# Chunk values right behind the turned weights, and the sum of their heads earlier on ScalarE and VectorE

**Trace summary.** The page is one execution under the profiler, slowest core; times in us unless marked ns, Lnnn a source line. Parts: engine busy times, 40 slices in busy tenths (PEclk is TensorE's granted clock), DMA queues, the critical chain, the costliest instruction groups (busy, mean ns, idle before and its releaser), DMA issues.

```text
span 462.1 us, 15177 instructions; the slowest of 8 cores (458.1 to 462.1 us)
## 1 busy us (share of the span) xinstructions
PE 432.3 (94%) x5826; PEld 363.8 (79%) x5826; DVE 415.0 (90%) x744; ACT 392.2 (85%) x834; POOL 330.0 (71%) x312
## 2 busy tenths in 40 slices
PE   2787999999999999999999999899999999999984
PEld 1466788888888888888888888788888878888873
DVE  4877999999999998999999999999999999999873
ACT  3468899889999989988988998879989978888864
POOL 4866988858877956977876888768788867467210
PEclk9998999999999999999999999999999999999997
DMA  6862100512120512220322120231311001310000
GB/s 164 264 200 77 42 24 20 162 48 70 56 60 21 160 49 69 56 58 18 113 96 70 56 58 19 62 126 40 107 43 34 26 25 30 117 44 22 17 7 18
DMA packets 15295, 31.73 MB, mean 69 GB/s; under 512 B 2220, under 2 KB 6264, under 8 KB 14584
## 3 DMA queue, kind: packets, MB, share of 16 engines
q1 hardware_dynamic: 15224, 30.76, 22.4%
HBM read 18.39 MB, written 0.56 MB: 41 GB/s over the span
## 4 chain that ended last, share of the span: by engine, by line
PE 56%; ACT 19%; DVE 15%; issue 7%; DMA 2%; SPq 0%; ACTq 0%; DVEq 0%
PE ps L314 9%; PE ps L327 7%; PE ps L341 6%; PE ps L302 6%; PE ps L598 6%; PE ps L304 5%; PE ps L303 5%; PE ps L351 4%; ACT qT L771 3%; DVE rprod L1165 3%; DVE ssq L1108 2%; PE ps L497 2%; ACT L878 2%; ACT sq L843 2%; ACT kT L780 2%
## 5 line engine op out<-in xcount | busy, mean ns | idle before, releaser
L1165 DVE TENSOR_TENSOR rprod<-ps,tab 128x1024 f32<-128x1024 f32 x96 | 117.0, 1220 | 11.9 <-PE ps L304 7.9
L1299 POOL TENSOR_TENSOR qs<-rprod 128x512 f32<-128x512 f32 x96 | 122.4, 1290 | 0.1
L1335 POOL TENSOR_TENSOR pr<-pr,rinv 128x512 f32<-128x512 f32 x48 | 50.1, 1043 | 99.8 <-DVE rinv L1103 99.8
L1315 POOL TENSOR_TENSOR qs<-qs,rr 128x512 f32<-128x512 f32 x96 | 98.1, 1043 | 5.5 <-ACT rr L761 5.0
L302 PE MATMUL ps<-wh,xl 128*128 128x512 f32 x144 | 66.8, 464 | 8.1 <-DVE cob L1228 3.6
L327 PEld LDWEIGHTS ps<-kT,qT 128*64 128x64 f32 x1536 | 49.5, 139 | 17.7 <-issue 14.2
L327 PE MATMUL ps<-kT,qT 128*64 128x64 f32 x1536 | 56.1, 227 | 3.5 <-ACT kT L780 3.4
L314 PE MATMUL ps<-con,qs 128*128 128x128 f32 x384 | 58.6, 276 | 0.4 <-DVE pt L1071 0.4
L1108 DVE TENSOR_REDUCE ssq<-sq 128x16 f32<-128x1024 f32 x48 | 58.3, 1214 | 0.7
L304 PE MATMUL ps<-wh,xh 128*128 128x512 f32 x144 | 58.2, 404 | 0.0
L303 PE MATMUL ps<-wl,xh 128*128 128x512 f32 x144 | 58.0, 403 | 0.0
(11 more groups left out here) (134 smaller groups left out, 965.4 us busy)
## 6 DMA issues: line engine op xcount, KB each, us to landing
vsh<-vnat SPq DMA_DIRECT2D x48, 192.0 KB, 2.4
raw<-in_Wqkv SPq DMA_DIRECT2D x5, 1536.0 KB, 9.4
wo<-in_Wo SPq DMA_DIRECT2D x6, 512.0 KB, 3.6
vsh<-vnat SPq DMA_DIRECT2D x36, 64.0 KB, 2.2
w<-in_W SPq DMA_DIRECT2D x6, 341.0 KB, 3.3
raw<-in_Wqkv SPq DMA_DIRECT2D x6, 256.0 KB, 7.6
w<-in_W SPq DMA_DIRECT2D x6, 192.0 KB, 2.6
rot<-in_rotary SPq DMA_DIRECT2D x1, 704.0 KB, 8.6
```

The lines of the kernel that those rows point to most:

```text
L1165: return nc.vector.tensor_tensor(prod[:, :, j, :].rearrange("p c (h d) -> p c h d", d=DH), ps[:, bank, :].rearrange("p (h d) -> p h d", d= ...
L1299: nc.gpsimd.tensor_tensor(qs[:, u % 2, j].rearrange("p (h s d) -> p h s d", s=2, d=HALF), prod[:, 0, j].rearrange("p (h s d) -> p h s d", ...
L1315: nc.gpsimd.tensor_tensor(q3, q3, rr[:, 8 * j:8 * j + 8].unsqueeze(2).broadcast_to([P, 8, DH]), ALU.mult).then_inc(ts["normed"], 1)
```

**Old kernel.**

- median of 3 runs: 466.4 us (465.77 to 466.81)
- profiled execution: 463.92 us, span 462.1 us on its slowest core (458.1 to 462.1)
- PE (TensorE matmul) busy: 432.3 us, 94%
- DVE (VectorE) busy: 415.0 us, 90%
- ACT (ScalarE) busy: 392.2 us, 85%
- POOL (GpSimd) busy: 330.0 us, 71%
- chain that ended last: PE 56%, ACT 19%, DVE 15%, issue 7%
- granted clock of TensorE, mean of core 0: 0.990

**Computes.**

```python
x = L0_attn_hidden_states                      # (8, 512, 128)
xn = _layernorm(x)
s = chunked_attention(xn)                      # 8 heads of 16, chunks of 12 tokens that see 24; relative positions, soft cap 50
g = silu(local_stack(xn))                      # DEPTH = 6 layers
x = x + s * g

# local_stack, per layer
x = attn_layer(shift_tokens(x), Wqkv[i], q_scale[i], k_scale[i], Wo[i]) + x   # 16 heads of 64, window 32, l2norm, rotary
x = ffn_layer(shift_tokens(x), ln_g[i], ln_b[i], W1[i], b1[i], W2[i], b2[i]) + x

# chunked attention, its end
attn = jax.nn.softmax(logits, axis=-1)
out = jnp.einsum('bhnck,bnkhd->bnchd', attn, v_ctx)
return out.reshape(B, nb * CHUNK, H * D)[:, :S] @ Wpost.T
```

**Modification.** In the six slots with chunk values, three things move in the order of an engine: the chunk values on TensorE, to right behind the turned weights; the first head on ScalarE, to ahead of the copy of the turned queries; the three other heads on VectorE, to ahead of the residual sum. No instruction is added or removed, and the waits stay those of the moved pieces.

```diff
+    def values_in(slot):
+
+        return any(group_at(slot, step) is not None for step in VALUE_STEPS)
 
     def tensor(pe):
...
                 turn_weights(slot)
+                if values_in(slot):
+                    chunk_step(slot)
                 turn_queries(slot)
                 chunk_projections(slot)
                 out_projection(slot)
-                chunk_step(slot)
+                if not values_in(slot):
+                    chunk_step(slot)
                 window_values(slot)
...
# ScalarE, behind the rounding of the weights
+            for half in range(2):
+                gr = group_at(slot, VALUE_STEPS[half])
+                if gr is not None:
+
+                    act.wait_ge(cs["heads_ready"], 2 * gr + half + 1)
+                    nc.scalar.activation(cob[:, half::2], ps[:, A:BB + 1, 0:12 * GQ], ACT.Copy,
+                                         scale=head(0)).then_inc(cs["first_head_taken"], 1)
             if slot % 2 == 1:
                 turned_queries(act, u - 1)
...
-            for half in range(2):
...
# VectorE
             next_tokens_left(dve, next_block(slot))
+            for half in range(2):
+                gr = group_at(slot, VALUE_STEPS[half])
+                if gr is not None:
+                    n = 2 * gr + half
+                    dve.wait_ge(cs["first_head_taken"], n + 1)
+                    for m in range(1, 4):
+                        if m > 1:
+                            dve.wait_ge(cs["other_heads_added"], 3 * n + m - 1)
+                        nc.vector.scalar_tensor_tensor(
+                            out=cob[:, half::2], in0=ps[:, A:BB + 1, m * 12 * GQ:(m + 1) * 12 * GQ], scalar=head(m),
+                            in1=cob[:, half::2], op0=ALU.mult, op1=ALU.add).then_inc(cs["other_heads_added"], 1)
             attended(dve, first)
             if slot % 2 == 1:
                 head_squares_summed(dve, u)
...
-            for half in range(2):
...
             if slot > 0:
                 squares_bounded(dve, u)
             sums(dve, u)
             inverse_sums(dve, u)
```

**Estimate beforehand.** Around the six value slots TensorE and VectorE were taken as both nearly full. Of at most 3.6 us, 1.6 from VectorE's lead plus part of the rest, against small delays, gave about 2: 466.4 - 2.0 = 464.4 us, range 463.1 to 466.2.

**Outcome.** The edit saved 0.57% of the run time.

The changed kernel takes 463.9 us (median of 6 runs) beside 466.4 us for the kernel before on the same chip: a ratio of 0.9943, 95% interval 0.992 to 0.9965, so between 1.6 and 3.7 us off (0.0035 and 0.008 of 466.4). One of the six runs stood at 518 us, with the cores of one half of the chip at a lower granted clock, and is left out of the ratio.

A forecast was written before the change was run, and what follows sets the result against it.

The forecast's parts named there:

- TensorE's wait for the last head: Value slots: TensorE waits to write the next queries' bank until VectorE adds the last head; at most 3.6 us vanishes.
- VectorE's 0.27 us a slot: Value slots' end: VectorE idles between reciprocal and next rotary product; its lead grows by this alone, 6 x 0.27 = 1.6 us.
- The part between 1.6 and 3.6 us: Slots behind the value slots: this rest of TensorE's removed wait is paid too where TensorE sets the pace.
- The centring matmul may wait 0.2 us: Value slots with a long token remainder: cost of the residual sum standing behind three head sums, 0.2 us.
- The way to a slower kernel: Value slots: guards just met, later queries' copy, residual sum and centring cost 0.5 us beyond 0.27 won; 467.8 us; slower: 0.07.

**Why the prediction was right, and where a step of it missed.**

The main cause of the gain: VectorE, which sets the pace around the six slots with chunk values (slots 21, 23, 31, 33, 41 and 43 of the program's pipeline), no longer waits there for TensorE's projection of the next queries. From the start of slot 21 to that of slot 47 that wait fell from 2.4 us (10 times) to 0.5 us (2 times), and the stretch from 228.0 to 226.2 us, while VectorE's busy time stayed (218.6 and 218.9 us). About half of what the six slots won was given back behind them, because a small VectorE instruction there ends only when GpSimd's rotary sums end. The forecast was 464.4 us, 2 us off; measured were 463.9 us, a ratio of 0.9943 (0.992 to 0.9965).

- **TensorE's wait for the last head (3.6 us) should vanish in all six slots.** It did. The 3.6 us were those of the slowest core, where one slot alone waits 1.47 us behind a VectorE instruction of 2.26 us that takes 1.03 us on other cores; on the core compared the wait was 2.8 us. Part of it turned into waits elsewhere: in one slot TensorE stands 0.41 us at the guard ahead of the chunk values, for the keys' rotary product.
- **Only VectorE's 0.27 us a slot are surely paid, 1.6 us in all.** The six slots gave 1.52 us (0.21 to 0.31 each), so the size is right. But it was not sure to be paid: slots 21 to 24 together take 35.98 us before and 35.96 after, as the next slot gives it back. That VectorE's idle time is what counts was tested from both sides. With the chunk values and the first head moved, but the three head sums left behind the squares' sum, the output projection is 0.95 us later and nothing fills the gap: VectorE waits 4.6 us in six waits for it, and the kernel takes 1.01 times the time before (1.0065 to 1.0134), 5.0 us more over the stretch. With two of the three head sums left out of the changed kernel, 4.1 us of VectorE's work, the six slots fell by another 1.08 us only: past about 0.3 us a slot VectorE waits for the output projection, and TensorE sets the pace.
- **The part between 1.6 and 3.6 us is paid where TensorE sets the pace behind.** Partly: slots 25 to 27, 34, 35, 42 and 44 to 46 gave 1.15 us. In slots 35 and 45 VectorE's waits for TensorE (0.16 and 0.15 us) are gone. In 26, 34, 42, 44 and 46, which gave 0.5 us of it, the way leads through ScalarE: VectorE's sum of the weights starts 0.03 us behind the end of ScalarE's exponentials in both kernels, and these end 7.03 us after the slot's start before and 6.94 after. ScalarE's wait for a matmul that TensorE runs among the next projections fell from 3.9 to 0.8 us over the stretch; that this is what brought the exponentials forward was not tested.
- **The step that was missing:** the sum had no term for time given back. Four slots behind (22, 24, 32, 36) are longer by 0.85 us together. VectorE's bounding of the squares, 0.17 us in most slots, takes 0.42 us there before (0.52 in slot 36) and 0.67 us after, as it ends only when GpSimd's rotary sums end. GpSimd's work hangs on VectorE's reciprocal of the slot before, which the change left where it was, so the next slot's earlier start only meets it sooner. Put behind the sum of the weights in these four slots alone, it takes 0.17 us, the slots fall from 8.27 to 7.81 us, and the kernel takes 0.9908 of the time before (0.9878 to 0.9939). That the total came out near the forecast is in part luck: two terms that the sum did not work out, 1.15 us gained behind and 0.85 given back, nearly cancel. 1.52 + 1.15 - 0.85 = 1.82 of the 1.84 us in the traces.
- **The centring matmul may wait 0.2 us behind the late residual sum.** On the core compared TensorE has no such wait. On a core where the remainder of the tokens takes 2.26 us it waits 1.1 us in that slot after the change and 0.3 us before, and that slot is shorter all the same (11.08 and 11.30 us).
- **The way to a slower kernel** (guards just met, output projection and residual sum later, 467.8 us) did not come, but its second half is real: it is what costs 5.0 us when VectorE's sums don't move along. Of the three moves VectorE's is the one that carries the gain: alone it shortens the stretch by 1.14 us of the 1.84 (ratio 0.996, 0.9921 to 1.0). The other two spare it the wait for a late first head, 1.3 us in four of the six slots.

On the instruction that waits for GpSimd, the Trainium skill, "SBUF — State Buffer", section "SBUF: two separate sides", says that VectorE and GpSimd share one pair of ports under an exclusive lock: a GpSimd instruction, or a VectorE one in a mode that uses two ports or with two inputs in SBUF beside a GpSimd one that reads SBUF, holds the pair for its whole instruction if it starts first, and the other engine fully blocks meanwhile. The trace agrees with a block of this kind: the bounding ends 0.03 us after GpSimd's sum, before and after the change, and not at a later time in proportion. That the bounding, with one input, runs in a mode of two ports is shown by no run here.

**What to carry to other kernels.**

When a reorder removes a wait of one engine, price it by the idle time of the engine that sets the pace: 2.8 us of TensorE's waits (3.6 us on the slowest core) were worth 1.8 us here. Moving a producer ahead delays what it overtakes, so move the consumer's filling work with it: with the three head sums left behind, the same move cost 5 us instead of winning 1.8. Then look one slot further for instructions that last longer than their usual time: they show where the gain is given back, and the place to move next.

**What the runs showed of the hardware.**

A VectorE instruction on 128 x 16 elements, all in SBUF, lasted 0.17 us where none of GpSimd's rotary sums ran beside it. Where one did, it ended 0.02 to 0.05 us after the end of a rotary sum, and lasted 0.38, 0.42, 0.52, 0.67 or 0.79 us, by how long before that end it began: 0.79 us in slot 22 with VectorE's move alone, where it began earliest. The squares' sum, a reduction of 128 x 1024 elements, lasted 1.21 us beside the rotary sums as without them, and the sum of the weights 0.67 to 0.69 us. The remainder of the tokens, with two inputs in SBUF, ended about 0.15 us after a GpSimd instruction in slots 21, 31 and 33, and in slots 21 and 31 it was held by a second one on some cores: 1.03 or 2.26 us for the same instruction with the same 0.39 us between GpSimd's start and its own. Which of the two happens stays open, and no experiment moved it. That so small an instruction as the bounding could take back half of what six slots had won, I had not expected.
